# First attention stage: merged operand loads per head, and the product with V for two query tiles at once

**Profile.** The page is one execution under the profiler, slowest core; times in us unless marked ns, Lnnn a source line. Parts: engine busy times, 40 slices in busy tenths (PEclk is TensorE's granted clock), DMA queues, the critical chain, the costliest instruction groups (busy, mean ns, idle before and its releaser), DMA issues. The chain is left out here.

```text
span 3221.7 us, 64736 instructions
## 1 busy us (share of the span) xinstructions
PE 2512.5 (78%) x22782; PEld 1629.4 (51%) x22782; DVE 2095.0 (65%) x3613; ACT 1544.0 (48%) x2590; POOL 900.4 (28%) x1319
## 2 busy tenths in 40 slices
PE   2799999889947967966877777756888888867667
PEld 1577777677724734745635535522333333235445
DVE  4578788778867647648786466556565666644554
ACT  1566666566635435436744344322444444443443
POOL 2433343333326026010052143102222222221121
PEclk7799999999978988978988888876777777778989
DMA  7555555555412002000020011032111111100000
GB/s 192 126 131 135 133 133 131 130 132 138 116 36 49 8 25 50 7 12 1 3 60 23 14 42 27 14 126 75 40 40 40 40 40 40 40 15 5 9 12 21
DMA packets 250811, 194.01 MB, mean 60 GB/s; under 512 B 64308, under 2 KB 216456, under 8 KB 248616
## 3 DMA queue, kind: packets, MB, share of 16 engines
q1 hardware_dynamic: 250664, 192.02, 23.3%
HBM read 112.69 MB, written 60.24 MB: 54 GB/s over the span
## 5 line engine op out<-in xcount | busy, mean ns | idle before, releaser
L2316 ACT ACTIVATE dh_probT<-dh_tt 128x1024 f32<-128x1024 f32 x288 | 291.4, 1028 | 369.4 <-PE dh_tt L2088 369.4
L748 DVE TENSOR_REDUCE ah_negmax<-ah_scores 128x1 f32<-128x1024 f32 x256 | 313.4, 1224 | 8.8
L2249 DVE TENSOR_REDUCE dh_tile_max<-dh_sa 128x8 f32<-128x1024 f32 x192 | 234.6, 1222 | 111.0 <-PE dh_sa L2053 110.6
L772 ACT ACTIVATE ah_probT<-ah_turned 128x512 f32<-128x512 f32 x256 | 152.9, 597 | 299.5 <-PE ah_turned L648 299.4
L648 PE MATMUL ah_turned<-ident_s,ah_prob 128*128 128x128 f32 x2048 | 289.9, 287 | 0.0
L788 ACT ACTIVATE ah_prob<-ah_scores,ah_negmax 128x1024 f32<-128x1024 f32 x256 | 283.7, 1108 | 11.8 <-DVE ah_negmax L748 11.8
L818 POOL TENSOR_TENSOR ah_far<-ah_masks,ah_raw 128x512 f32<-128x512 f32 x128 | 134.1, 1048 | 468.3 <-ACT ah_raw L778 467.7
L648 PEld LDWEIGHTS ah_turned<-ident_s,ah_prob 128*128 128x128 f32 x2048 | 256.1, 158 | 0.3 <-issue 0.3
L2117 PE MATMUL dh_outp<-dh_probT,dh_v 128*32 128x512 f32 (+3 forms) x1536 | 236.8, 661 | 3.3 <-ACT dh_outT L2321 2.5
L745 DVE TENSOR_TENSOR ah_scores<-ah_scores,ah_cwin 128x256 f32<-128x256 f32 (+1 forms) x256 | 106.4, 416 | 161.9 <-PE ah_scores L638 159.3
L733 DVE COPY ah_probT<-ah_turned 128x512 f32<-128x512 f32 x256 | 176.6, 690 | 26.8 <-PE ah_turned L648 26.5
(11 more groups left out here) (500 smaller groups left out, 6146.9 us busy)
## 6 DMA issues: line engine op xcount, KB each, us to landing
aa_win<-ah_band SPq DMA_DIRECT2D x128, 256.0 KB, 4.2
ah_pwin<-aa_win SPq DMA_DIRECT2D x128, 192.0 KB, 3.2
ah_cwin<-aa_win SPq DMA_DIRECT2D x128, 192.0 KB, 3.7
ffn0a_v_prev<-ffn0a_v_own SPq DMA_DIRECT2D x14, 520.0 KB, 4.5
ffn1a_v_prev<-ffn1a_v_own SPq DMA_DIRECT2D x14, 520.0 KB, 4.8
dh_q_s<-df_qh SPq DMA_DIRECT2D x64, 96.0 KB
dh_k_s<-df_kh SPq DMA_DIRECT2D x64, 96.0 KB
dh_q_t<-df_qh SPq DMA_DIRECT2D x64, 96.0 KB, 2.4
```

Source lines behind the costliest of these rows:

```text
L748: dve.tensor_reduce(negmax[:, s % 2:s % 2 + 1], row, AX.X, ALU.max, negate=True).then_inc(max_ready, 1)
L772: act.activation(probT[:, s % 2, 0:QT // 2, :], turned[:, 0:QT // 2, :], ACT.Copy).then_inc(kept_a, 1)
L2249: dve.tensor_reduce(dst, src, AX.X, ALU.max).then_inc(s_max, 1)
L2316: act.activation(probT[:, j], tt[:, (TS * par + j) % 2], ACT.Exp).then_inc(exp_done, 1)
```

**Timings so far.**

| what | before |
|---|---|
| median of three runs | 3221.74 us |
| profiled execution, its span | 3223.4 us, 3221.7 us |
| first product with V, last product with V (start) | 110.2 us, 896.1 us |
| busy in the stretch 300 to 600 us: PE, DVE, ACT, POOL | 278.15, 243.68, 188.39, 113.70 us |
| granted TensorE clock there, DMA share | 0.94, 0.55 |
| PE, product with V (L660), 4096 of 128 columns | 173.0 us |
| PE, sum of parts (L669), 512; idle before its weight loads | 103.4 us; 53.9 us |
| DVE copy of the product (L717), 256 of 128x128 | 71.9 us, mean 281 ns |
| DVE add of the window (L745), 128x256 | mean 432 ns |
| DVE reduce (L748), DVE copy of the turned half (L733), mean | 1224 ns, 690 ns |
| ACT exponential (L788), ACT copy of the turned half (L772), mean | 1108 ns, 597 ns |
| PE idle until the window's DMA (L633 after `ah_cwin`) | 54.9 us in 26 waits |
| SyncE's queue idle until a band store has landed (L589) | 242.6 us in 63 waits |
| PE, transposes of probabilities (L648), 2048 of 128 columns | 289.9 us |
| end of preparation: eight issues for far terms (L359, L360) | 57.35 to 64.36 us |

**Computes.**

```python
scores = jnp.einsum('bhqd,bhkd->bhqk', q, k) / scale
c2p = jnp.take_along_axis(c2p_att, clip(rel + 32, 0, 63), axis=-1)   # q . pos_k, by relative position
p2c = jnp.swapaxes(jnp.take_along_axis(p2c_att, clip(-rel + 32, 0, 63), axis=-1), -1, -2)
scores = scores + (c2p + p2c) / scale
probs = jax.nn.softmax(scores, axis=-1)
ctx = jnp.einsum('bhqk,bhkd->bhqd', probs, v)
out = _layernorm(ctx @ Wo + bo + hidden_states)
```

**Change tried.**

1. `kf` is stored with 18 rows, so that the far rows of `kp_s` and of `km_s` come in one load each in place of two. A new DRAM array `kxf` holds the far rows of `kx_s` already cut to half tiles, so that they come in one load with contiguous rows in place of two strided ones. A head has nine operand loads in place of twelve. The preparation stores more: 26 constant stores in place of 10 (half of them from ScalarE's queue, half from SyncE's), and 24 stores of far terms at its end in place of 8.
2. `times_v`, the copy of its product and `add_parts` run in every second step, for two query tiles at once: 256 columns in a product and in the copy, and two products of `gather` one after the other. `probT` and `outT` are twice as large.
3. At the stage's start the operand buffers and the margins of `pwin` are cleared by VectorE in place of GpSimd, the first band load is issued once three buffers are clear, and the first bands wait neither for the margins nor for the masks.

```diff
@@ -243,17 +243,18 @@
-        kf = st.dram("kf", (2, G, FARROWS, SEQ), BF16)
+        kf = st.dram("kf", (2, G, 2 * FARROWS, SEQ), BF16)
+        kxf = st.dram("kxf", (G, 2 * FARROWS, SEQ // 2), BF16)
...
@@ -292,7 +293,20 @@
+
+        def store_constants(eng, b):
+
+            eng.wait_ge(filled, 3)
+            gs = slice(b * HEADS, (b + 1) * HEADS)
+            eng.dma_start(qf[gs, 6:9, :], ones[:]).then_inc(constants, 16)
+            for half in range(2):
+                r = half * FARROWS
+                for sign in range(2):
+                    for rows, src in ((slice(r, r + 3), (ones, zeros)[sign]), (slice(r + 3, r + 6), (zeros, ones)[sign])):
+                        eng.dma_start(kf[sign, gs, rows, :], src[:]).then_inc(constants, 16)
+                        if sign != half:
+                            eng.dma_start(kxf[gs, rows, :], src[:, :, 0:SEQ // 2]).then_inc(constants, 16)
 
         def load(sp):
...
@@ -311,14 +325,7 @@
                     sp.dma_start(flat, zwin[:, 0:QT * 257].rearrange("p (t c) -> p t c", t=QT)).then_inc(stored, 16)
-            for b in range(BATCH):
-                gs = slice(b * HEADS, (b + 1) * HEADS)
-                sp.dma_start(qf[gs, 6:9, :], ones[:]).then_inc(stored, 16)
-                sp.dma_start(kf[0, gs, 0:3, :], ones[:]).then_inc(stored, 16)
-                sp.dma_start(kf[0, gs, 3:6, :], zeros[:]).then_inc(stored, 16)
-                sp.dma_start(kf[1, gs, 0:3, :], zeros[:]).then_inc(stored, 16)
-                sp.dma_start(kf[1, gs, 3:6, :], ones[:]).then_inc(stored, 16)
-
+            store_constants(sp, 1)
...
@@ -357,8 +364,16 @@
                         sp.dma_start(qf[gs, 3 * sign:3 * sign + 3, :], far_parts[sign * HEADS:(sign + 1) * HEADS, :, ts]).then_inc(stored, 16)
-                        sp.dma_start(kf[sign, gs, 6:9, :], far_parts[(2 + sign) * HEADS:(3 + sign) * HEADS, :, ts]).then_inc(stored, 16)
-                        n += 2
+                        far_k = far_parts[(2 + sign) * HEADS:(3 + sign) * HEADS, :, ts]
+                        for half in range(2):
+                            rows = slice(half * FARROWS + 6, half * FARROWS + 9)
+                            sp.dma_start(kf[sign, gs, rows, :], far_k).then_inc(stored, 16)
+                        own = slice((1 - sign) * FARROWS + 6, (1 - sign) * FARROWS + 9)
+                        for part in range(3):
+                            sp.dma_start(kxf[gs, own][:, part].rearrange("g (t c) -> g t c", t=QT),
+                                         far_k[:, part].rearrange("g (t h c) -> g t h c", t=QT, h=2)[:, :, 0, :]).then_inc(stored, 16)
+                        n += 6
+                sp.wait_ge(constants, 16 * 13 * BATCH)
                 sp.wait_ge(stored, 16 * n)
...
@@ -456,6 +471,7 @@
                 ln.norm.scalar(act)
                 for c in range(NCH):
                     ln.keep(act, c)
+                store_constants(act, 0)
                 act.wait_ge(evac, 8)
                 for i in range(2):
                     act.activation(parts[:, i, 0, :], val[:, i, :], ACT.Copy).then_inc(high_done, 1)
@@ -512,9 +530,9 @@
-        probT = st.sb("probT", [P, 2, QT, P])
+        probT = st.sb("probT", [P, 2, QT, 2, P])
         v_s = st.sb("v", [P, 2, QT, VCOLS])
-        outT = st.sb("outT", [P, 2, P])
+        outT = st.sb("outT", [P, 2, 2, P])
         gather = st.sb("gather", [P, HD])
...
@@ -524,8 +542,8 @@
-        outp = sums[:, 0:P]
-        ctxp = sums[:, P:P + QT * HD].rearrange("p (t e) -> p t e", t=QT)
+        outp = sums[:, 0:2 * P]
+        ctxp = sums[:, 2 * P:2 * P + QT * HD].rearrange("p (t e) -> p t e", t=QT)
...
@@ -560,18 +582,16 @@
 
+                    far = slice(STACK, KROWS)
                     upper, lower = slice(STACK, STACK + FARROWS), slice(STACK + FARROWS, KROWS)
                     halves = lambda a: a.rearrange("r (t h c) -> r t h c", t=QT, h=2)
                     q_far, q_rows = halves(qf[g]), q_s[:, par, :]
-                    for dst, src in ((q_s[0:STACK, par, :], qh[g]), (kp_s[0:STACK, par, :], kh[g]),
+                    for dst, src in ((q_s[0:STACK, par, :], qh[g]), (kp_s[0:STACK, par, :], kh[g]), (km_s[0:STACK, par, :], kh[g]),
                                      (halves(q_rows[upper])[:, :, 0, :], q_far[:, :, 0, :]),
                                      (halves(q_rows[lower])[:, :, 1, :], q_far[:, :, 1, :]),
-                                     (kp_s[upper, par, :], kf[0, g]), (kp_s[lower, par, :], kf[0, g]),
-                                     (km_s[0:STACK, par, :], kh[g]), (km_s[upper, par, :], kf[1, g]),
-                                     (km_s[lower, par, :], kf[1, g]),
                                      (kx_s[0:STACK, par], halves(kh[g])[:, :, 0, :]),
-                                     (kx_s[upper, par], halves(kf[1, g])[:, :, 0, :]),
-                                     (kx_s[lower, par], halves(kf[0, g])[:, :, 0, :])):
+                                     (kp_s[far, par, :], kf[0, g]), (km_s[far, par, :], kf[1, g]),
+                                     (kx_s[far, par].rearrange("r t c -> r (t c)"), kxf[g])):
                         sp.dma_start(dst, src).then_inc(base_ops[par], 16)
 
@@ -598,13 +618,14 @@
+                sp.wait_ge(ops_clear, 3)
+                load_band(0, 0)
                 sp.dma_start(masks[:, 0, :], cst["mask_c"]).then_inc(mask_loaded, 16)
                 sp.dma_start(masks[:, 1, :], cst["mask_p"]).then_inc(mask_loaded, 16)
                 sp.dma_start(gather[:], cst["gather8"]).then_inc(mask_loaded, 16)
                 sp.wait_ge(ops_clear, 4)
-                load_band(0, 0)
+                load_head(0, 0)
                 load_band(1, 1)
-                load_head(0, 0)
                 window_trip(0, 0)
                 passes(sp, run)
@@ -648,44 +669,46 @@
...
-                def times_v(n, s, g):
-
-                    if s % QT == 0:
+                def times_v(m, n, s, g):
+
+                    if s % QT == 1:
                         pe.wait_ge(v_placed, g + 1)
                     pe.wait_ge(kept_a, n + 1)
                     pe.wait_ge(kept_v, n + 1)
-                    since(pe, out_kept, n)
+                    since(pe, out_kept, m)
                     for kt in range(QT):
                         r = kt % 4 * 32
-                        mm = pe.matmul(outp[r:r + VCOLS, :], v_s[:, s // QT, kt, :], probT[:, s % 2, kt, :],
+                        mm = pe.matmul(outp[r:r + VCOLS, :], v_s[:, s // QT, kt, :],
+                                       probT[:, s // 2 % 2, kt].rearrange("p j n -> p (j n)"),
                                        start=kt < 4, stop=kt >= 4, tile_position=(0, r), skip_group_check=True)
                     mm.then_inc(pv_done, 1)
 
-                def add_parts(n, s, g):
-
-                    pe.wait_ge(out_kept, n + 1)
-                    if s % QT == 0:
+                def add_parts(m, s, g):
+
+                    pe.wait_ge(out_kept, m + 1)
+                    if s % QT == 1:
                         since(pe, ctx_kept, g)
-                    pe.matmul(ctxp[:, s % QT, :], outT[:, s % 2, :], gather[:], start=True,
-                              stop=True).then_inc(gathered, 1)
+                    for j in range(2):
+                        mm = pe.matmul(ctxp[:, s % QT - 1 + j, :], outT[:, s // 2 % 2, j, :], gather[:], start=True, stop=True)
+                    mm.then_inc(gathered, 1)
...
-                            pe.wait_ge(base_ops[par], 192 * (i + 1))
+                            pe.wait_ge(base_ops[par], 144 * (i + 1))
-                        if t == V_LAG + 1:
+                        if t == V_LAG + 3:
-                        if not (first and s < V_LAG):
-                            times_v(*back(i, s, V_LAG, NSTEP))
-                        if not (first and s < V_LAG + 1):
-                            add_parts(*back(i, s, V_LAG + 1, NSTEP))
+                        if s % 2 == 1 and not (first and s < V_LAG):
+                            times_v(duo(i, s - V_LAG), *back(i, s, V_LAG, NSTEP))
+                        if s % 2 == 1 and not (first and s < V_LAG + 2):
+                            add_parts(duo(i, s - V_LAG - 2), *back(i, s, V_LAG + 2, NSTEP)[1:])
@@ -694,27 +717,28 @@
-                pe.wait_ge(mask_loaded, 48)
-                pe.wait_ge(corners, 6)
+                pe.wait_ge(mask_loaded, 48)
+                pe.wait_ge(margins, 4)
-                for k in range(V_LAG, -1, -1):
-                    if k > 0:
-                        times_v(*back(G // 2, 0, k, NSTEP))
-                    add_parts(*back(G // 2, 0, k + 1, NSTEP))
-                    if k > V_LAG - TURN_LAG:
-                        turn(QT * G - (k - V_LAG + TURN_LAG), NSTEP - (k - V_LAG + TURN_LAG))
+                for k in (2, 1):
+                    turn(QT * G - k, NSTEP - k)
+                for k in (5, 3, 1):
+                    m, at = duo(G // 2, -k), back(G // 2, 0, k, NSTEP)
+                    if k < 5:
```

(93 more changed lines are left out.)

**After the run.** Run time went down by 1.8%.

The kernel after takes 3165.08 us (3160.18 to 3168.94) beside 3222.08 us before: a ratio of 0.9822, 95% interval 0.9803 to 0.9841, or 57 us less. The forecast of 3178 us, range 3150 to 3207 us, had the direction right and 13 us too little gain.

A forecast was written before the change was run, and what follows sets the result against it. The prediction took SyncE's queue, 24.8 us a head, as the bound, with compute about 22 us. Loop -56, start -6, preparation +15 from 3222 gave 3175 us, put at 3178 us for step imbalance; range 3150 to 3207 us.

The forecast's parts named there:

- The loop's gain: SyncE's queue per head: merged operand loads save 2.0 us, counted as 1.8 us; 31 x 1.8 = 56 us less.
- the discount of 0.2 us: Per head, 1.8 us counted of 2.0, since waits for band stores may grow when loads ahead are issued closer.
- The pairs as neutral: Product over 256 columns: saves about 0.2 us TensorE wait, 0.14 us VectorE copy per pair; compute unchanged, about 22 us a head.
- The way to a slower kernel: Long odd step delays turned copies: pair costs 0.8 us more, compute 25.3 us a head, about 3245 us; slower 0.07.
- The start: Stage's start: first bands no longer wait for GpSimd's clears until 81.51 us; gains some 6 us.
- Preparation: Before the stage: 16 more issues at its end lose 12 us, ScalarE-queue constants and strided stores maybe 3 us; 15 us.
- The sum: Whole kernel: 3222 - 56 - 6 + 15 = 3175 us, put at 3178 us for some imbalance of the steps.
- an imbalance of the steps: Heads' loop, odd steps long and even ones short: moved the forecast from 3175 us to 3178 us.

**Why the prediction was right, and which terms were mis-sized.**

**The main cause: SyncE's queue set the period of a head, and the merged loads made it shorter.** TensorE was busy 93% of the stage's middle and yet not the bound. From one head's first band load to the next's the queue took 24.8 us, made of issues and of two waits of some 3.8 us for band stores to land; after, it took 22.7 us, with 15.49 us from band store to next head in both. In a later measurement, in which both kernels were slower, the whole change gave 0.9837 of the time before, in place of 0.9822. There the merged loads alone gave 0.9876 and the paired product alone 0.9985. Six more loads a head that nothing reads, 2.27 us of issue time, put 2.1 us on the period of the new kernel and 58 to 67 us on its time, while the same six from ScalarE's queue, with TensorE not waiting for them, cost 4 us.

**The loop's gain: right in mechanism, too small in size.** The prediction took 2.0 us a head from the issue times and kept only 1.8, because waits for band stores might grow: 56 us. The measured period fell by 2.24 us, and the stretch from first to last exponential by 68.1 us. The issues from first operand load to band store account for 2.09 us of the 2.24, close to the 2.0; another 0.10 us came from band stores that were read back sooner, the rest is spread over the head. So the discount of 0.2 us, which had no row behind it, was the wrong way here: 246.0 us of waits in 64 before, 244.2 us in 64 after. It was no empty fear, though. In the later measurement the waits were 263.0 us with the paired product alone, 268.3 us with the merged loads alone and 270.9 us with the whole change, 0.17 and 0.25 us a head more, though each is a single trace.

**The pairs as neutral: right.** The compute was to stay at some 22 us a head. Two steps took 5.15 us as before, the pairs alone gave 0.15%, and taking the pairs out of the new kernel cost 4.4 us. They do save 0.23 us of TensorE and 0.15 us of VectorE in a pair, but on engines that went on waiting for the window's DMA (43.6 us of TensorE after, 66.2 us before). The way to a slower kernel, a long odd step that delays the turned copies, did show, but small: TensorE waited 7.6 us in all for VectorE's copy of the turned half, and 14.4 us in place of 4.3 us for ScalarE's copy of a band. Both waits are also there with the pairs alone (7.0 and 14.6 us); in the two kernels that had merged loads and the narrow product the first is missing and the second was 4.5 us. On this way a pair was to cost 0.8 us more; the two waits grew by 17.7 us over 128 pairs, 0.14 us each, and no time shows a loss from them.

**The start: right in kind, 8.4 us in place of 6.** The first bands ran 5.6 us behind the stage's first clear in place of 14.1 us (91.73 - 86.16 and 81.51 - 67.46), and the first exponential came 8.4 us sooner behind it.

**Preparation: nearly right in sum, wrong in parts.** 15 us were forecast, 12 of them for the last stores and 3 for constants and strided stores; 18.7 us came. The last stores of far terms took 17.0 us in place of 7.0 us (66.53 to 83.53, and 57.35 to 64.36): 10 us. The other 9 came from the constants. SyncE's own thirteen constant stores took 25.5 us (20.41 to 45.87), where ten had taken 13.9 us (20.46 to 34.34); behind them its stores of the table ended at 52.59 us, and the stores of q followed without a wait at 52.64 us, in place of 43.53 us. ScalarE's thirteen, 21.5 us long, outlasted the gap in which it had been idle: its first bfloat16 part started at 40.64 us in place of 31.03 us. That path was almost as late, with the parts of q ready at 51.5 us in place of 43.5 us, but it was not the last to end. The two queues moved in step, with stores that started within 0.01 us of each other at 25.68, 35.16 and 36.67 us; that either was slow because of the other is argued, not shown.

**The sum: part of its nearness is luck.** The forecast of 44 us less was made of -56 for the loop, -6 for the start, +15 for preparation and +3 for an imbalance of the steps that no row supports. To the end of the stage the two traces have -68.1, -8.4, +18.7 and +1.3, or -56.5 us. The terms for loop and start were 12.1 and 2.4 us too small, and preparation, 3.7 us too small the other way, took some of that back. The later stages, which the change leaves alone, were 6.7 us shorter in these two executions, of which the medians, 57 us apart, keep little.

**What to carry to other kernels.**

A queue that issues in program order and waits in between for its own stores is an engine with a period: measure from an issue to the same issue one turn later, and compare with the turn. If its only waits are for its own transfers, a microsecond of issue time per turn is close to a microsecond of the loop (2.27 us gave 2.11 us here), however busy TensorE looks; merge loads or let an idle engine issue them, early enough that nobody waits. Before adding stores to a one-time stage, look for the queue that everything behind it waits for: here 3 more on SyncE's queue beside 13 on ScalarE's made that queue 9.1 us late, and on ScalarE the issues lay ahead of work in program order and outlasted its idle gap.

**What the runs showed of the hardware that was not expected.**

- Issue time on SyncE's queue hangs on the shape: 18 contiguous rows of 1 or 2 KB took 0.28 to 0.39 us, 48 rows of 2 KB 0.32 to 0.38 us, 48 rows in eight pieces of 128 bytes 0.62 us, but 9 rows in eight such pieces 0.84 us each (1.68 us for two). Fewer rows cost more; why stays open.
- The same kernel after had a period of 22.70 us in the first measurement and 23.70 us in a later one, where the waits for band stores were 270.9 us in place of 244.2 us, 0.83 us a head of the 1.00. The kernel before was slower there, too, by 24 to 29 us. The record does not name the chip of the first measurement, so a slower chip may be the reason, but that is not shown. On one and the same chip the kernel before also moved by 4.7 us from one occasion to the next, as much as the 4.4 us that the paired product was worth in the new kernel.
- Constant stores cost 0.4 to 3 us each on ScalarE's queue in the preparation, 21.5 us for thirteen, where SyncE's queue was storing at the same time and took 25.5 us for its thirteen; SyncE's queue alone had taken 13.9 us for ten.
